# A four-layer graph network on one core: pacing small indirect transfers, and two changes of loading order

### What is the reference?

```python
edge_index = jnp.stack([src, dst])
x = _layernorm(x + _L0_gnn_ref(x, edge_index, W, b))            # normalised sum over neighbours
x = _layernorm(x + _L1_gnn_ref(x, src, dst, ...))               # two layers of means over neighbours
x = _layernorm(x + _L2_gnn_ref(x, edge_index, ...))             # attention, 4 heads of 64, then W_up
x = _layernorm(x + _L3_gnn_ref(x, edge_index, edge_type_8, ...))
# in L3: u = x @ root + bias + sum over r of mean_r(x[src]) @ weight[r], r = 0..7
#        z = concat([u, x]) @ w_gate + b_gate;  tanh(u) * z + x * (1 - z)
```

### What was edited?

Every transfer of the three trains first waits for the one two places before it, on one of two semaphores in turn. The conversion of the next V half to its two parts moves from the end of a half into the middle of the following one, on DVE and ACT. `AHEAD` is 9, not 3: so many units of the dense product stand before the first gathered rows. In the last stage the sums of a tile are loaded by a function of their own, those of tiles 0 and 1 ahead of the rest, and ACT issues the output stores instead of SP.

```diff
--- before.py
+++ after.py
@@ -61,7 +61,7 @@
 NGB, NMS, NRR = 6, 4, 4
 HELD = 8
 UNITS = [(g, n, k) for g in range(LATE_G, ALL_G) for n in range(3) for k in range(8)]
-AHEAD = 3
+AHEAD = 9
 BETWEEN = [range(AHEAD + (len(UNITS) - AHEAD - HELD) * c // NCK, AHEAD + (len(UNITS) - AHEAD - HELD) * (c + 1) // NCK)
            for c in range(NCK)]
 LAG2 = 2
@@ -223,11 +223,11 @@
         ww_in = [landed(f"ww_in{i}") for i in range(2)]
         wd_in, wlr_in, xl_out, ed_out = landed("wd_in"), landed("wlr_in"), landed("xl_out"), landed("ed_out")
         slab_w, u_out = [landed(f"slab_w{i}") for i in range(6)], [landed(f"u_out{i}") for i in range(NU)]
-        u_fill, ci_out, ci_in, rec_fill = landed("u_fill"), landed("ci_out"), landed("ci_in"), landed("rec_fill")
-        rec_put, mt_out, rec_in = landed("rec_put"), landed("mt_out"), landed("rec_in")
+        u_fill, ci_out, rec_fill = landed("u_fill"), landed("ci_out"), landed("rec_fill")
+        mt_out, rec_in = landed("mt_out"), landed("rec_in")
         rows_in, em_put = [landed(f"rows_in{i}") for i in range(NG)], landed("em_put")
         dg_in = landed("dg_in")
-        em_in, cg_in = [landed(f"em_in{i}") for i in range(3)], landed("cg_in")
+        em_in, edge_io = [landed(f"em_in{i}") for i in range(3)], [landed(f"edge_io{i}") for i in range(2)]
         wu_in, x2_in, sx_in = landed("wu_in"), landed("x2_in"), [landed(f"sx_in{i}") for i in range(2)]
         v_in, u_in = [landed(f"v_in{i}") for i in range(2)], [landed(f"u_in{i}") for i in range(5)]
         y_out, yl_out = [landed(f"y_out{i}") for i in range(5)], [landed(f"yl_out{i}") for i in range(4)]
@@ -1577,7 +1577,8 @@
                     V.at["ed", i] = V.n
                 dve.tensor_tensor(ed[0:r, i0:i1, :], ed[0:r, i0:i1, :], dg[0:r, i0:i1, None].broadcast_to([r, m, 4]),
                                   ALU.add).then_inc(*t)
-            w.wait_ge(*cg_in("cg"))
+            for s in edge_io:
+                w.wait_ge(*s("cg"))
             dve.tensor_scalar(out=cg[:, :], in0=cg[:, :], scalar1=1.0, scalar2=None, op0=ALU.max).then_inc(*V.tick("cg"))
 
 
@@ -1794,8 +1795,8 @@
                         add_up(r, i, j)
                         if r == 1 and j == 0:
                             low_x3(i)
-                    if 2 * r + j + 2 < 2 * NBR:
-                        low_up(2 * r + j + 2)
+                        if i == 7 and 0 < 2 * r + j < 2 * NBR - 1:
+                            low_up(2 * r + j + 1)
                     if r == 1:
                         for q in range(6 * j, 6 * j + 6) if j == 0 else range(6, NS2):
                             low_late(q)
@@ -2371,8 +2372,8 @@
                             normalise_x3(i)
                         if r == 1 and j == 0:
                             high_x3(i)
-                    if 2 * r + j + 2 < 2 * NBR:
-                        high_up(2 * r + j + 2)
+                        if i == 6 and 0 < 2 * r + j < 2 * NBR - 1:
+                            high_up(2 * r + j + 1)
                     if r == 1:
                         for q in range(6 * j, 6 * j + 6) if j == 0 else range(6, NS2):
                             high_late(q)
@@ -2428,6 +2429,9 @@
                         high_of_unit(n)
                     if c - LAG2 >= NCK - 48 and (c - LAG2 - NCK + 48) % 3 == 0:
                         high_gate((c - LAG2 - NCK + 48) // 3)
+                if c == LAG2 + 1:
+                    for n in range(AHEAD):
+                        store_unit(n)
                 if c > LAG2:
                     for n in BETWEEN[c - LAG2 - 1]:
                         store_unit(n)
@@ -2467,6 +2471,8 @@
                 w.wait_ge(*V("rs4", i))
                 act.activation(t[0:r, :], t[0:r, :], ACT.Identity, scale=rsd[0:r, i:i + 1],
                                bias=nmr[0:r, i:i + 1]).then_inc(*A.tick("on", i))
+                w.wait_ge(*A("on", i))
+                act.dma_start(out[128 * i:128 * i + r, :], t[0:r, :]).then_inc(*out_put[i % 3].tick(i))
 
             scaled_sum(0)
             scaled_sum(1)
@@ -2525,9 +2531,10 @@
             def times(t):
 
                 w.wait_ge(*bd_out("bd"))
+                w.wait_ge(*edge_io[t % 2].now())
                 pool.indirect_dma_start(
                     out=cg[:, t:t + 1], out_offset=None, in_=BD.rearrange("a b -> (a b)").rearrange("(c d) -> c d", d=1),
-                    in_offset=bass.IndirectOffsetOnAxis(ap=adr[:, 0, t:t + 1], axis=0)).then_inc(*cg_in.tick("cg"))
+                    in_offset=bass.IndirectOffsetOnAxis(ap=adr[:, 0, t:t + 1], axis=0)).then_inc(*edge_io[t % 2].tick("cg"))
 
             w.wait_ge(*P("z", 9, 1))
             pool.memset(recf[:, :, 0], SKIP).then_inc(*G.tick())
@@ -2538,16 +2545,19 @@
             w.wait_ge(*V("cix"))
             w.wait_ge(*ci_out("ci"))
             for t in range(ET):
+                w.wait_ge(*edge_io[t % 2].now())
                 pool.indirect_dma_start(
                     out=rec[:, t, 2:3], out_offset=None, in_=CI.rearrange("a b -> (a b)").rearrange("(c d) -> c d", d=1),
-                    in_offset=bass.IndirectOffsetOnAxis(ap=cix[:, t:t + 1], axis=0)).then_inc(*ci_in.tick("ci"))
-            w.wait_ge(*ci_in("ci"))
+                    in_offset=bass.IndirectOffsetOnAxis(ap=cix[:, t:t + 1], axis=0)).then_inc(*edge_io[t % 2].tick("ci"))
+            for s in edge_io:
+                w.wait_ge(*s("ci"))
             w.wait_ge(*V("adr", 1))
             w.wait_ge(*rec_fill("rec"))
             for t in range(ET):
+                w.wait_ge(*edge_io[t % 2].now())
                 pool.indirect_dma_start(
                     out=REC, out_offset=bass.IndirectOffsetOnAxis(ap=adr[:, 1, t:t + 1], axis=0), in_=rec[:, t, :],
-                    in_offset=None, bounds_check=REC_PAD - 1, oob_is_err=False).then_inc(*rec_put.tick("rec"))
+                    in_offset=None, bounds_check=REC_PAD - 1, oob_is_err=False).then_inc(*edge_io[t % 2].tick("rec"))
 
             def put_logits(t):
                 w.wait_ge(*V("ee", t // NB))
@@ -2558,7 +2568,8 @@
                     in_=ee[:, t, :], in_offset=None, bounds_check=TPAD * N - 1, oob_is_err=True).then_inc(*em_put.tick("last"))
 
             w.wait_ge(*xl_out("last"))
-            w.wait_ge(*rec_put("rec"))
+            for s in edge_io:
+                w.wait_ge(*s("rec"))
             for t in range(ET):
                 a, m = (t // NB) % NG, t % NB
                 if t // NB >= NG:
@@ -2928,7 +2940,7 @@
                 load_late(q)
 
 
-            def load_rows(i):
+            def load_sums(i):
                 r, a = ROWS[i], i % 2
                 s = slice(128 * i, 128 * i + r)
                 if i >= 2:
@@ -2938,25 +2950,25 @@
                 if i >= 2:
                     w.wait_ge(*V("u", i - 2))
                 sp.dma_start(ro[a][0:r, :], RD[0, s, :]).then_inc(*sum_in[a].tick(i))
+
+            def load_rest(i):
+                r, a = ROWS[i], i % 2
+                s = slice(128 * i, 128 * i + r)
                 if i >= 2:
                     w.wait_ge(*V("o", i - 2))
                 sp.dma_start(zq[a][0:r, :], RD[1, s, :]).then_inc(*zx_in[a].tick())
                 sp.dma_start(xr[a][0:r, :], X3[s, :]).then_inc(*zx_in[a].tick(i))
 
-            def put_out(i):
-                r = ROWS[i]
-                w.wait_ge(*A("on", i))
-                sp.dma_start(out[128 * i:128 * i + r, :], oo[i % 3][0:r, :]).then_inc(*out_put[i % 3].tick(i))
-
             w.wait_ge(*P("lu", ALL_G - 1, NT - 1))
             for s in (*r_put, *rd_out, x3_out):
                 w.wait_ge(*(s("last") if s is not x3_out else s("x3")))
-            load_rows(0)
-            load_rows(1)
-            for i in range(NT):
-                if i + 2 < NT:
-                    load_rows(i + 2)
-                put_out(i)
+            load_sums(0)
+            load_sums(1)
+            load_rest(0)
+            load_rest(1)
+            for i in range(2, NT):
+                load_sums(i)
+                load_rest(i)
             for s in signals:
                 if s.step == 16:
                     w.wait_ge(s.h, s.total)
```

### What does the profiler show before the change?

How to read it: one execution, slowest core, us unless ns; L and a number is a source line. 1 busy time by engine, 2 the same in 40 slices (tenths; PEclk the granted TensorE clock), 3 DMA queues, 4 the chain that set the end, 5 groups by cost and what they waited for, 6 DMA issues and landing times. The chain is left out here.

```text
span 4083.5 us, 42432 instructions
## 1 busy us (share of the span) xinstructions
PE 3027.5 (74%) x16465; PEld 1907.4 (47%) x16465; DVE 1897.7 (46%) x3363; ACT 1045.7 (26%) x1358; POOL 1662.9 (41%) x1468
## 2 busy tenths in 40 slices
PE   5999651199316315999799977998977878987966
PEld 5566540088205204997344423435945553333433
DVE  7566640146001302435544442433854354987856
ACT  0133210121000001112221211213834343554433
POOL 3787037400671572000666675761100003776511
PEclk8999975599657657999899988998998989999978
DMA  8666740043101102324555543434467685887442
GB/s 280 150 138 143 297 133 15 26 134 101 32 2 51 49 13 89 115 103 144 162 178 163 178 144 112 143 95 174 171 241 252 213 279 172 295 287 248 147 153 100
DMA packets 305032, 604.50 MB, mean 148 GB/s; under 512 B 95412, under 2 KB 112793, under 8 KB 303452
## 3 DMA queue, kind: packets, MB, share of 16 engines
q1 hardware_dynamic: 109814, 287.24, 20.7%
q0 software_dynamic: 98896, 137.13, 12.8%
q10 hardware_dynamic: 96120, 177.42, 12.3%
HBM read 427.55 MB, written 218.05 MB: 158 GB/s over the span
## 5 line engine op out<-in xcount | busy, mean ns | idle before, releaser
L446 PE MATMUL ps<-wb,xh 128*128 128x256 f16 (+1 forms) x2560 | 451.4, 279 | 205.7 <-issue 165.5
L726 PE MATMUL ps<-sl,x 128*128 128x512 f16 (+1 forms) x1120 | 434.1, 388 | 91.7 <-ACT ue L2236 75.7
L2590 POOL DMA_INDIRECT gm<-YD,gix x195 | 230.4, 1182 | 572.8 <-DMA YD<-yl 479.2
L728 PE MATMUL ps<-sl,x 128*128 128x512 f16 (+1 forms) x1120 | 433.7, 387 | 11.5 <-issue 11.1
L727 PE MATMUL ps<-sl,x 128*128 128x512 f16 (+1 forms) x1120 | 434.1, 388 | 7.9 <-issue 6.6
L446 PE MATMUL ps<-wb,xl 128*128 128x256 f16 (+1 forms) x1280 | 357.6, 279 | 81.2 <-issue 81.2
L446 PEld LDWEIGHTS ps<-wb,xh 128*128 128x128 f16 (+1 forms) x2560 | 258.0, 102 | 255.4 <-issue 182.8
L2567 POOL DMA_INDIRECT gl<-XL,ei x167 | 179.2, 1073 | 427.8 <-DMA XR<-xrn 377.2
L2510 POOL DMA_INDIRECT T<-cnt,adr x167 | 273.7, 1639 | 103.4 <-DMA T<-cnt,adr 43.1
L2541 POOL DMA_INDIRECT rec<-CI,cix x167 | 157.8, 945 | 308.3 <-DMA CI<-hv 254.8
L2393 ACT ACTIVATE ms<-gm,rc 128x1024 f16<-128x1024 f32 x195 | 217.8, 1142 | 152.0 <-DMA gm<-YD,gix 79.9
(11 more groups left out here) (385 smaller groups left out, 6085.9 us busy)
## 6 DMA issues: line engine op xcount, KB each, us to landing
UD<-ue ACTq DMA_DIRECT2D x126, 256.0 KB
yb<-UD SPq DMA_DIRECT2D x126, 256.0 KB, 7.6
YD<-yb ACTq DMA_DIRECT2D x126, 256.0 KB, 3.0
rf<-in_W_early ACTq DMA_DIRECT2D x112, 256.0 KB
sw<-in_W_early SPq DMA_DIRECT2D x112, 256.0 KB
EM<-neg ACTq DMA_DIRECT2D x40, 625.0 KB
eb<-EM SPq DMA_DIRECT2D x9, 2500.0 KB, 9.1
slab<-T SPq DMA_DIRECT2D x27, 625.0 KB, 6.1
```

Of the source, the lines that this page charges most:

```text
L446: i = pe.matmul(ap, l, r, start=(q == 0), stop=(q == len(pairs) - 1))
L726: pe.matmul(ps[0:r, :], high, t[:, 0, :], start=(k == 0), stop=False)
L728: i = pe.matmul(ps[0:r, :], low, t[:, 0, :], start=False, stop=(k == 7))
L2590: pool.indirect_dma_start(out=gm[c % NGB][:, :], out_offset=None, in_=YD, in_offset=bass.IndirectOffsetOnAxis(ap=gix[:, c:c + 1], axis=0), ...
```

### What were the times without the change?

| what | value |
|---|---|
| median of the timed runs | 4061.81 us |
| the profiled execution: its time, its span | 4085.29 us, 4083.5 us |
| busy share: PE, DVE, ACT, POOL | 74%, 46%, 26%, 41% |
| mean granted clock of PE | 0.864 |
| the row gather (L2567) waited for the projection's store | 377.2 us, once, until 1944 us |
| PE waited for DVE's addition of the V stage (L1743) | 55.0 us (L446), 21.3 us (L451) |
| DVE waited for ACT's copy of V (L1710 for L1967) | 131.0 us |
| transfers in the V stage: highest rate of a 10 us slice from 3200 to 3400 us | 376 GB/s |

### What happened to the run time?

The kernel now needs 12.4% less time.

| | before | after |
|---|---|---|
| median of the timed runs | 4054.55 us | 3561.69 us (3544.35 to 3617.98) |
| ratio | | 0.8759, interval 0.8696 to 0.8822 |
| span of the profiled run | 4083.5 us | 3542.6 us |
| mean granted clock of PE | 0.864 | 0.928 |
| first row gather of layer 2 | 1944.0 us | 1482.2 us |

The gain is 493 us in the medians. The ratios compare only runs within 1.5% of the fastest run of their kernel, which leaves out the one of 3617.98 us. Of the 541 us between the two profiled spans, 462 lie ahead of the first row gather, 37 between it and the V stage (1067 to 1030 us), 17 in the V stage, 8 in the sum stage and 16 in the last.

What follows compares the result with a forecast made beforehand. With the stall gone, GpSimd's trains were taken to set the limit. From 4062 us, 510 for the earlier row stage, 35 for the last stage and 35 for the V stage came off: 3480, given as 3490, range 3400 to 3680.

Steps and rivals of the forecast that it cites:

- The stall and its return: In the three trains' stretches PE nearly stops; two in flight should end this, giving back some 190 us each on PE's path.
- the missing bound on the transfers in flight: Claimed cause of the stall in the three trains: transfers issued without waiting for earlier ones, since waiting transfers show none.
- GpSimd becomes the limit: Three trains at 1.7 us a transfer take 850 us, ending near 1420; the row stage, from 1944, gains about 510 us.
- The rest of the change: Gains outside the trains: 35 us in the last stage, 35 us in the V stage, 3 us at most from AHEAD.
- 35 us for the last stage: Loads released from the previous output store: the 20.6 us period loses 4 to 5 us a tile over eight tiles.
- 35 for the V stage: Half of PE's 76 us wait for V-stage additions should return, as transfers there already run near 340 GB/s.
- the units further ahead: Six more units of the dense product before the first gathered rows: 3 us at most.
- The opposite case named: Stall comes from the kind of transfer; trains 40 us longer each, about 4110 us; slower by over 1% had chance 0.06.

### Why was the prediction right, and where it was not?

**The main cause.** Before the change GpSimd issued three trains (`cg`, `ci` and `REC`) of 167 small indirect transfers each, one every 1.25 us. At that pace the other engines almost stop: between 560 and 780 us PE started 165 matmuls, after the change 1636. The waits stretch the trains to 1.74 to 1.90 us a transfer on average. That ends the stall but for traces, moves the first row gather from 1944 to 1482 us, and that carries the gain: 493 us in the medians. The kernel after with the waits taken out again took 4040 us, against 4081 us for the kernel before on the same chip.

**The stall and its return: right in effect, wrong in its reason.** The prediction read from the profile that the engines stop in the stretches of the three trains and that bandwidth is not the cause, and it said that two in flight would end it. That held. But it held the missing bound on the transfers in flight responsible. Its ground was that transfers which wait for earlier ones show no stall; those it named, the count adds and the last logit writes, come 2.2 and 2.9 us apart, so they fit a limit on the pace as well. The runs showed the pace in its place:

| transfers of the trains | us apart, most of them | matmuls in 60 us of the `ci` train's stretch (1060 to 1120) | gathers start | time |
|---|---|---|---|---|
| four in flight | 1.25 | 22 | 1942.0 us | 4043 us |
| two memsets between, no wait | 1.38 | 63 | 1658.6 us | 3758 us |
| three memsets between, no wait | 1.54 | 532 | 1468.1 us | 3547 us |
| five memsets between, no wait | 1.85 | 552 | 1557.5 us | 3657 us |
| the change: two in flight | uneven, here 1.46 on average | 342 | 1482.2 us | 3562 us |

A memset here is a tiny GpSimd instruction that only takes up time. The kernel before took 4081 or 4082 us beside the first four, 4055 us beside the change; it started 22 matmuls in those 60 us, as with four in flight. With four in flight the waits never bound (0.3 us once in 167), and the stall was whole. With three memsets between the transfers and no wait for any of them there was none, and the kernel gained as much as by the change (ratio 0.8691, interval 0.8639 to 0.8742, against 0.8759, 0.8696 to 0.8822). The change's own row lies where its pace puts it, between 1.38 and 1.54 us.

So that two in flight were enough was in part luck. They were because, beside busy engines, some of the transfers take long to come back: half of the distances in the `cg` train are 1.40 us or less, near the 1.38 us that stalls when it is even, and the long ones bring the average to 1.90 us. With those waits as the only change 117 transfers went out in 160 us of the `cg` train, 1.37 us each, with PE quiet, and the stall lasted in the run whose trace was taken (3753 us). Other runs of that kernel took down to 3617 us, as they would if the stall takes hold in some and not in others, which their traces would have to show.

**GpSimd becomes the limit: right, its size a little off.** The prediction said that the projection would be ready near 1375 us and that the trains would end after it. The projection's last store went out at 1359.75 us, and PE stood idle from 1412 to 1532 us for want of the gathers. The mis-sized term is the pace: 1.7 us was taken, from lone writes 2.9 us apart; measured were 1.90, 1.74 and 1.78 us on average. The gathers started at 1482 us where 1420 was said, a gain of 462 us. The prediction's own 1420 would be a gain of 524 us; it put 510 in its sum without saying why.

The Trainium skill (DMA: Bandwidth & Descriptors, Anatomy of one DMA — SWDGE (gpsimd) path) puts about 2.0 us of fixed cost on a transfer issued by GpSimd, most of it the confirmation that the data has landed. The trace agrees in kind: the small writes that wait for one another go out every 2.9 us, of which 0.97 are the issuing instruction.

**The rest of the change: right in direction, too large.** It was put at 35 us for the last stage, 35 for the V stage, and at most 3, left out of the sum, for the units further ahead. All three together gave 1.05%, about 43 us, in the run without the train waits. In the profiles the V stage went from 414 to 397 us. PE's wait for DVE's additions went from 76 to 6 us, but 50 us of waiting for the conversion of the V half itself (L1711) took its place. The 340 GB/s by which the prediction halved this term is the rate of the busier 10 us slices; the mean over the V stage was 236 GB/s. The last stage's period fell by 2.2 us a tile, not 4 to 5: the store is out of the chain, but the `zq` and `xr` loads, which wait for the tile before last, stand ahead of the sums, and the `ro` load needs 6.75 us instead of 5.3. That is 16 us (198 to 182 us).

**The sum.** The terms came to 3480 us, given as 3490. With the 48 us by which the gathers gained less and the 30 us too much for the rest they make 3558; 3562 was measured, against a kernel before whose median was 4055 us and not the 4062 the sum began with. The opposite case named (4110 us) was that the stall comes from the kind of transfer, not from how many are in flight, and that slower trains only cost time. Its first half held; what did not is that the slower trains still stall. Its price of 40 us for each train belongs to a pace of 1.5 us; at the prediction's own 1.7 us it would have been 75.

### What carries over to other kernels?

When PE's instructions come far apart, its wait is "issue" and the transfers move hardly any bytes, look for what another engine is issuing at that time and how often, and space it out. The pace has a best value. Of the three tried with memsets, at 1.38 us the kernel took 3758 us, at 1.54 us 3547 us, at 1.85 us 3657 us, because a slower train delays what waits for its end: the gathers started at 1468 us with the middle pace and at 1557 us with the slowest. A wait for completion gives a pace that varies with what else is running (1.24 to 7.5 us in the `ci` train of the change); a fixed spacer keeps a shortest distance (1.53 us with three memsets) and leaves only the long ones to chance.

### What did the runs show of the hardware?

Small indirect transfers (128 elements of 4 bytes) at 1.25 us apart slow PE to one matmul every 2.80 us, with a weight load half way between two of them. PE in the kernel before, 65 us into the second train (start us, us, instruction, idle before):

```profile
1104.14 0.37 PE L446 MATMUL ps<-hlo,am 98*128 98x256 f16 x1 [2.43 <-issue]
1106.94 0.37 PE L446 MATMUL ps<-wb,xh 128*98 128x256 f16 x1 [2.43 <-issue]
1109.74 0.37 PE L446 MATMUL ps<-wb,xh 128*98 128x256 f16 x1 [2.43 <-issue]
1112.54 0.37 PE L446 MATMUL ps<-wb,xl 128*98 128x256 f16 x1 [2.43 <-issue]
```

The onset is gradual: matmuls 0.11 us apart at 1042 us, 1.4 us at 1052, about 2.8 us from 1063 us on, with the train begun at 1035.3. The stall outlasts the train: its last issue is at 1245.8 us, and the matmuls are 2.1 to 2.8 us apart until 1262. Yet the packets are gone by then. The software queue in 10 us of the train moved (packets, MB, share):

```profile
q0 software_dynamic: 256, 0.00, 1.9%
```

That is 8 transfers of 32 packets each, as many as are issued, and from 1248 us on it moves nothing. What it is that fills up and drains, and why PE's issue hangs on it, stays open. The pace was varied in the `cg` and `ci` trains alone.

Rows of 1 KB are no exception. In the row stage of the kernel before, the gathers of whole rows and the logit writes between them come 1.64 us apart on average, and PE works (3059 matmuls from 1950 to 2760 us, granted clock 0.93). But from 2399 to 2447 us they come 1.38 us apart on average, hardly any of them waits, and PE thins out in the same way, its idle time put down to "issue":

```profile
2380.00:2400.00 20.00, 20.00 (x95) 9.24 (x93) 8.94 (x11) 4.16 (x6) 14.08 (x14) 1.00 0.55 167
2427.00:2447.00 20.00, 11.62 (x24) 2.32 (x22) 6.17 (x8) 1.26 (x2) 15.48 (x15) 0.57 0.42 119
```

Other stretches as dense (15 transfers from 2720 to 2740 us) keep PE at 95 matmuls, so for these transfers the limit is not found.

The profile's end of such an instruction does not show when its data is there. The Trainium skill says so (Perfetto Trace Analysis, DMA Instruction — SWDGE (GPSIMD)): it is when the last descriptor is written. The trace agrees: the instruction of a lone logit write takes 0.97 us, but each waits for the one before and they come 2.9 us apart.
